# First layer of a graph kernel: VectorE copies one bank of three tiles of eleven in place of one whole tile

## The chip, the cores and the metric

One core of one Trainium2 chip. The metric is the device time of one execution in microseconds (us); lower is better. Before the change it is 3283.41 us, the median of 3 runs (3280.99 to 3286.66).

## The reference, cut to what matters

A graph of 12500 nodes and 212500 edges, 32 features a node. The first layer is a normalised sum over neighbours, the second builds messages with weights from an MLP on the edge features; a layer norm follows each.

```python
def _L0_gnn_ref(edge_index, x):            # first layer
    row, col = edge_index
    deg = segment_sum(ones, col)
    dinv = where(deg > 0, rsqrt(maximum(deg, 1)), 0)
    return segment_sum(x[row] * (dinv[row] * dinv[col])[:, None], col)
...
x = _layernorm(x + _L0_gnn_ref(edge_index, x))
x = _layernorm(x + _L1_gnn_ref(x, edge_index, edge_attr_4, edge_attr_32, ...))   # second layer
```

## The kernel before, in words

The edges are sorted by their target node and cut into tiles of 128 edges, 1664 tiles in all. The first layer treats them in two ways at once.

**Gathered chunks.** 49 chunks of 16 tiles (784 tiles) are fetched from a table in HBM by indirect DMAs of GpSimd (POOL in the profile), one instruction a tile (`gather_rows`, L567). When a chunk has landed, TensorE sums it into the target nodes with 16 matmuls (`window_sums`, L771), for which VectorE has made one-hot matrices (`one_hots`, L1206). The chunks have two buffers. POOL waits for the chunk two before it to be summed and, four tiles at a time, for a pace count that TensorE raises as it goes (`s_pace`, L578); its sequencer meets these waits ahead of the gathers that it has already handed to its engine.

**Counted units.** 80 units of 11 tiles (880 tiles) need no gather. For each tile VectorE makes two one-hot operands (`spread_tile`, L1338 and L1340), TensorE counts with 3 matmuls into 3 banks of PSUM how often each node is a source (`count_tile`, L831), and the 3 x 363 counts are copied to bf16 in SBUF (`evict`: L636 on ScalarE, L1347 on VectorE). After a unit's 11 tiles TensorE multiplies the counts with the whole node table, 98 matmuls spread over the next unit (`apply_counts`, L846); ScalarE takes the result out (`take_rows`, L645), TensorE places it (`place_unit`, L857) and VectorE adds it (`add_unit`, L1375).

The ring of counts in PSUM has two places of three banks each, so tile i + 2 can be counted when tile i has been copied. The one-hot operands have 5 buffers (`KR`), so VectorE runs up to 5 tiles ahead. Every engine has its work written out in a fixed order: TensorE's `turn(u)` counts the 11 tiles of unit u, applies unit u - 1 between them, sums the chunks due in this unit after tile 7 and turns finished sums to rows (`sums_to_rows`, L818) after tile 4 where a group of nodes is complete (7 groups, g in `groups_at`). VectorE's loop makes the operands of tile t and then copies the tile made four steps earlier, if it is one of its own:

```python
DVE_TILES = (5,)
...
made = u * UT + t - (KR - 1)
if 0 <= made < DT and made % UT in DVE_TILES:
    evict(made // UT, made % UT)
```

Behind that in the same step come, by t: adds of gathered sums (t = 1), one-hots of a chunk (t = 4), add of a unit (t = 6), placing (t = 8), and, where a group is complete, the norm of its rows (t = 9, L1269 to L1292).

The second layer begins when the first layer's last rows are in HBM; the change leaves it as it is.

Of the kernel before, what the change touches and what calls it, by code (L numbers as in the profile page):

```python
# [22 lines left out]
TWIN = 11  # L23
# [3 lines left out]
UPP = 8  # L27
DVE_TILES = (5,)
CPP = 5
# [22 lines left out]
def gnn_program(nc, x_d, src_d, dst_d, first_d, efT_d, sh_d, w1_d, b1_d, w2_d, si_d, out_d):  # L52
# [33 lines left out]
    def dve_evicts(i):  # L86
        return len(DVE_TILES) * (i // UT) + sum(t < i % UT for t in DVE_TILES)

    def act_evicts(i):
        return i - dve_evicts(i)  # L90

# [57 lines left out]
    with ctx:  # L149
# [451 lines left out]
        def _(act):  # L601
# [26 lines left out]
            def evict(u, t):  # L628
                i = u * UT + t
                act.wait_ge(s_count, i + 1)  # L630
                if t == 0 and u == 1:
                    act.wait_ge(s_low_part, 1)
                elif t == 0 and u >= 2:
                    act.wait_ge(s_evict, act_evicts(UT * (u - 1)))
                    act.wait_ge(s_apply, u - 1)
                act.activation(counts[u % 2][:, :, t * TWIN:(t + 1) * TWIN].rearrange("p (r h) w -> p r h w", r=RANGES),  # L636
                               ps_ring[i % 2].rearrange("p r (h w) -> p r h w", w=TWIN),
                               ACT.Copy).then_inc(s_evict, 1)

# [18 lines left out]
            for u in range(U + 1):  # L658
                for t in range(UT if u < U else 0):
                    if u == 0 and t == 2:  # L660
                        middle_part()
                    if t not in DVE_TILES:
                        evict(u, t)
                if u >= 1:
                    take_rows(u - 1)
                if u in groups_at and groups_at[u] < NG - 1:
                    deviations(0, groups_at[u])
# [46 lines left out]
        def _(pe):  # L714
# [108 lines left out]
            def count_tile(i):  # L823
                pe.wait_ge(s_spread, i + 1)
                if i >= 2:
                    if (i - 2) % UT in DVE_TILES:
                        pe.wait_ge(s_evict_d, dve_evicts(i - 1))
                    else:
                        pe.wait_ge(s_evict, act_evicts(i - 1))
                for r in range(RANGES):  # L830
# [165 lines left out]
        def _(dve):  # L996
# [345 lines left out]
            def evict(u, t):  # L1342
                i = u * UT + t
                dve.wait_ge(s_count, i + 1)
                if u >= 2:
                    dve.wait_ge(s_apply, u - 1)
                dve.tensor_copy(counts[u % 2][:, :, t * TWIN:(t + 1) * TWIN].rearrange("p (r h) w -> p r h w", r=RANGES),  # L1347
                                ps_ring[i % 2].rearrange("p r (h w) -> p r h w", w=TWIN)).then_inc(s_evict_d, 1)

# [317 lines left out]
```

## Time and profile before

| | |
|---|---|
| median of 3 runs | 3283.41 us (3280.99 to 3286.66) |
| the profiled execution | span 3285.1 us from its first to its last instruction |
| busy share | VectorE (DVE) 88%, TensorE matmuls (PE) 78%, POOL 73%, ScalarE (ACT) 39% |
| first layer's gathers on POOL | from 82.09 to 1142.54 us |
| second layer's gathers | from 1171.41 us on |

The profiled execution shows no time around its span, and its span lies among the three timed runs, so sums can be made against the span and carried over to the median. The busy shares are means over two layers with different limits: the change touches the first alone, a third of the span, and is to be judged by what is waited for there.

### The profile page before, as it was taken

Reading aid. Unit: us, or ns where it says so; the run is one execution under the profiler, and the core shown is the slowest. Engines: PE = TensorE matmul, PEld = TensorE weight load, DVE = VectorE, ACT = ScalarE, POOL = GpSimd, SP = SyncE. Lnnn points to the kernel's source line nnn. Section 1 sums busy time; section 2 is a strip of 40 time slices with the busy share of each in tenths; the row PEclk is TensorE's granted clock in tenths of the full one; section 3 lists DMA queues with packets and bytes.
Section 4 is the critical chain, followed back from the end, with each engine's and each line's share of the span. In section 5 each row is a group of like instructions: output and inputs, shape, how many; then the busy total and the mean of one; then the engine's idle time right before and its main releaser. Section 6 shows DMA issues by size and latency. Waiting matters only on the chain.

```text
span 3285.1 us, 48226 instructions
## 1 busy us (share of the span) xinstructions
PE 2565.3 (78%) x16782; PEld 1518.9 (46%) x16782; DVE 2879.4 (88%) x5078; ACT 1266.1 (39%) x1963; POOL 2396.7 (73%) x2477
## 2 busy tenths in 40 slices
PE   5788898988888867777777777777777777777776
PEld 4566676666666643333333333333333334333333
DVE  7777887878777749999999999999999999999997
ACT  3788887888888821111111111111111111111111
POOL 1777777777777747777777777777777777777775
PEclk7899999999999978899988988989888888888898
DMA  3111111111111111111111111111111111111112
GB/s 79 45 20 20 20 20 20 20 19 20 20 20 20 30 30 28 28 28 29 31 28 28 29 28 28 28 28 28 29 31 28 28 28 28 29 28 28 29 32 37
DMA packets 169490, 93.10 MB, mean 28 GB/s; under 512 B 112489, under 2 KB 155305, under 8 KB 169129
## 3 DMA queue, kind: packets, MB, share of 16 engines
q0 software_dynamic: 78336, 46.43, 9.5%
q1 hardware_dynamic: 90921, 43.61, 5.4%
q8 instruction: 141, 2.31, 0.3%
q14 instruction: 92, 0.75, 0.1%
HBM read 82.64 MB, written 7.22 MB: 27 GB/s over the span
## 4 chain that ended last, share of the span: by engine, by line
POOL 33%; DVE 27%; PE 16%; issue 15%; ACT 7%; DMA 1%; DVEq 1%; POOLq 0%; SPq 0%; ACTq 0%
POOL gathered L567 33%; DVE stage L1536 9%; PE ps L831 7%; ACT room L636 7%; DVE prod_all L1526 5%; PE ps L846 4%; DVE prod_all L1520 4%; DVE gathered L1206 2%; DVE stage L1510 1%; DVE stage L1506 1%; DVE prod_all L1340 1%; PE ps L771 1%; PE ps L818 1%; PE ps L738 1%; DVE stage L1545 1%
## 5 line engine op out<-in xcount | busy, mean ns | idle before, releaser
L567 POOL DMA_INDIRECT gathered<-x_table,idx x1664 | 1573.2, 945 | 542.1 <-issue 501.3
L636 ACT ACTIVATE room<-ps 128x1089 bf16<-128x1089 f32 x800 | 881.9, 1204 | 177.7 <-PE ps L831 177.3
L567 POOL DMA_INDIRECT gathered<-split_table,efT_all x752 | 770.8, 1025 | 240.1 <-issue 226.4
L952 PE MATMUL ps<-w2t,hT 128*128 128x512 f32 x1664 | 881.6, 656 | 17.8 <-ACT hT L687 17.8
L1536 DVE TENSOR_REDUCE stage<-prod_all 128x192 f32<-128x1536 f32 x416 | 725.7, 1745 | 3.2
L831 PE MATMUL ps<-prod_all,lane 128*128 128x363 bf16 x2640 | 568.6, 325 | 110.1 <-ACT room L636 66.0
L952 PEld LDWEIGHTS ps<-w2t,hT 128*128 128x128 f32 x1664 | 346.0, 214 | 376.6 <-issue 247.0
L687 ACT ACTIVATE hT<-ps,b 128x512 f32<-128x512 f32 x208 | 142.9, 687 | 886.5 <-PE ps L940 886.5
L846 PE MATMUL ps<-stage,room 128*128 128x96 bf16 x7840 | 472.0, 208 | 0.0
L846 PEld LDWEIGHTS ps<-stage,room 128*128 128x128 bf16 x7840 | 426.7, 99 | 81.3 <-issue 3.2
L940 PE MATMUL ps<-efT_all,w 128*128 128x512 f32 x416 | 265.4, 725 | 241.4 <-DMA sh<-in_sh 240.9
L1340 DVE TENSOR_SCALAR prod_all<-near_lanes,key 128x1092 bf16<-128x1092 f16 x880 | 448.7, 510 | 0.0
L1520 DVE TENSOR_TENSOR prod_all<-ps,stage 128x768 f32<-128x768 f32 x416 | 398.2, 957 | 49.7 <-PE ps L952 35.3
L695 ACT ACTIVATE stage<-gathered 128x64 f32<-128x64 f32 x416 | 104.8, 252 | 836.6 <-DMA gathered<-x_table,idx 836.5
L947 PE MATMUL ps<-b2p,ones_b 128*128 128x512 bf16 x832 | 292.1, 438 | 161.8 <-DVE prod_all L1526 161.1
L1526 DVE TENSOR_TENSOR prod_all<-ps,stage 128x768 f32<-128x768 f32 x416 | 393.7, 946 | 0.0
L1338 DVE TENSOR_SCALAR lane<-low_lanes,low 128x129 bf16<-128x129 f16 x880 | 246.3, 280 | 131.5 <-PE ps L831 126.0
L784 PEld LDWEIGHTS ps<-gathered,stage 128*128 128x128 f32 x1664 | 239.6, 192 | 205.8 <-DVE stage L1545 130.9
L784 PE MATMUL ps<-gathered,stage 128*128 128x152 f32 x1664 | 258.0, 299 | 90.6 <-DVE stage L1545 90.6
L831 PEld LDWEIGHTS ps<-prod_all,lane 128*128 128x128 bf16 x2640 | 205.7, 99 | 241.8 <-DVE prod_all L1340 116.1
L947 PEld LDWEIGHTS ps<-b2p,ones_b 128*128 128x128 bf16 x832 | 75.8, 106 | 428.9 <-DVE prod_all L1526 296.8
L940 PEld LDWEIGHTS ps<-efT_all,w 128*128 128x128 f32 x416 | 80.7, 217 | 305.1 <-DMA sh<-in_sh 254.1
(156 smaller groups left out, 1560.0 us busy)
## 6 DMA issues: line engine op xcount, KB each, us to landing
efT_all<-in_efT SPq DMA_DIRECT2D x104, 256.0 KB
gathered<-x_table,idx POOLq DMA_INDIRECT x1664, 2.4
gathered<-split_table,efT_all POOLq DMA_INDIRECT x752
sh<-in_sh SPq DMA_DIRECT2D x104, 32.0 KB
split_table<-stage SPq DMA_DIRECT2D x1, 2352.0 KB, 7.3
idx<-in_src SPq DMA_DIRECT2D x104, 8.0 KB, 1.6
scaled_x_table<-room SPq DMA_DIRECT2D x2, 784.0 KB, 3.4
x_table<-x_sb SPq DMA_DIRECT2D x7, 224.0 KB, 4.5
```

The lines of the kernel that those rows point to most:

```text
L567: pool.indirect_dma_start(to, None, table, bass.IndirectOffsetOnAxis(ap=at, axis=0)).then_inc(landed, 16)
L636: act.activation(counts[u % 2][:, :, t * TWIN:(t + 1) * TWIN].rearrange("p (r h) w -> p r h w", r=RANGES), ps_ring[i % 2].rearrange("p r ( ...
L784: mm = pe.matmul(ps_pair, msg[k][:, SPC * t:SPC * (t + 1), :].rearrange("p s f -> p (s f)"), oh[1][k][:, t::TPS, :], start=(t == 0), stop= ...
L831: mm = pe.matmul(ps_ring[i % 2][:, r, :], ohlow[:, i % LR, 0:P], spread[i % KR][:, r * RW:(r + 1) * RW], start=True, stop=True)
L846: mm = pe.matmul(ps_dense, counts[u % 2][:, h, :], table[:, h, :], start=(h == 0), stop=(h == NP - 1))
L940: pe.matmul(ps_h2, w1[:, 2 * m:2 * m + 2, :].rearrange("p g h -> p (g h)"), efT[k], start=True, stop=True).then_inc(s_h, 1)
L947: pe.matmul(ps_bank[j % 2][v], ones_b[:], b2p[:].rearrange("p h f -> p (h f)"), start=True, stop=False)
L952: mm = pe.matmul(ps_bank[j % 2][v], hT[j // 2][:, t * P:(t + 1) * P], w2t[:].rearrange("p h c o i -> p (h c o i)"), start=False, stop=True)
L1340: dve.tensor_scalar(spread[i % KR], near_lanes[:], key[:, i:i + 1], None, ALU.is_equal).then_inc(s_spread, 1)
L1520: dve.tensor_tensor(prod[b][:, :, 0:3], ps_w[b][:, :, 0:3 * MUL * MUL].rearrange("p t (c o i) -> p t c o i", c=3, o=MUL), feat[k][:, cut]. ...
L1526: dve.tensor_tensor(prod[b][:, :, 3:6], ps_w[b][:, :, 3 * MUL * MUL:].rearrange("p t (o i) -> p t o i", o=MUL).unsqueeze(2) .to_broadcast( ...
L1536: dve.tensor_reduce(msg[k][:, TPG * j:TPG * (j + 1), 2 * MUL:DM], prod[j % 2].rearrange("p t c o i -> p t (c o) i"), AX_X, ALU.add).then_i ...
```

## The change

ScalarE now takes part in every tile. For tiles 2, 5 and 8 of the 11 it copies the first two banks (66 x 11 counts) and VectorE the third (33 x 11); before, VectorE copied all three banks of tile 5, and ScalarE those of the other ten. TensorE waits for both copies where there are two.

```diff
-DVE_TILES = (5,)
+DVE_TILES = (2, 5, 8)
+ACT_RANGES = 2
...
     def act_evicts(i):
-        return i - dve_evicts(i)
+        return i
+
+    def evicted(places, ring, ranges):
+        cut = slice(ranges.start * HR, ranges.stop * HR)
+        return (places[:, cut, :].rearrange("p (r h) w -> p r h w", r=ranges.stop - ranges.start),
+                ring[:, ranges, :].rearrange("p r (h w) -> p r h w", w=TWIN))
...
-                act.activation(counts[u % 2][:, :, t * TWIN:(t + 1) * TWIN].rearrange("p (r h) w -> p r h w", r=RANGES),
-                               ps_ring[i % 2].rearrange("p r (h w) -> p r h w", w=TWIN),
-                               ACT.Copy).then_inc(s_evict, 1)
+                to, of = evicted(counts[u % 2][:, :, t * TWIN:(t + 1) * TWIN], ps_ring[i % 2],
+                                 slice(0, ACT_RANGES if t in DVE_TILES else RANGES))
+                act.activation(to, of, ACT.Copy).then_inc(s_evict, 1)
...
-                    if t not in DVE_TILES:
-                        evict(u, t)
+                    evict(u, t)
...
                     if (i - 2) % UT in DVE_TILES:
                         pe.wait_ge(s_evict_d, dve_evicts(i - 1))
-                    else:
-                        pe.wait_ge(s_evict, act_evicts(i - 1))
+                    pe.wait_ge(s_evict, act_evicts(i - 1))
...
-                dve.tensor_copy(counts[u % 2][:, :, t * TWIN:(t + 1) * TWIN].rearrange("p (r h) w -> p r h w", r=RANGES),
-                                ps_ring[i % 2].rearrange("p r (h w) -> p r h w", w=TWIN)).then_inc(s_evict_d, 1)
+                to, of = evicted(counts[u % 2][:, :, t * TWIN:(t + 1) * TWIN], ps_ring[i % 2], slice(ACT_RANGES, RANGES))
+                dve.tensor_copy(to, of).then_inc(s_evict_d, 1)
```

On ScalarE, the end of a unit and the next unit of eleven tiles before (`room` is the buffer of counts, `ps` PSUM, `rows_u` what `take_rows` writes, `std` the deviations of a complete group of nodes):

```order
L645 ACTIVATE rows_u<-ps 128x96
L636 ACTIVATE room<-ps 128x99x11 x10
L645 ACTIVATE rows_u<-ps 128x96
L650 ACTIVATE std<-var,eps 128x14
L636 ACTIVATE room<-ps 128x99x11 x10
```

and one unit now (the code has moved down by some lines, L636 is L644 and L645 is L651):

```order
L644 ACTIVATE room<-ps 128x99x11 x2
L644 ACTIVATE room<-ps 128x66x11
L644 ACTIVATE room<-ps 128x99x11 x2
L644 ACTIVATE room<-ps 128x66x11
L644 ACTIVATE room<-ps 128x99x11 x2
L644 ACTIVATE room<-ps 128x66x11
L644 ACTIVATE room<-ps 128x99x11 x2
L651 ACTIVATE rows_u<-ps 128x96
```

Ten copies of three banks became eight of three banks and three of two.

On VectorE, the end of a unit in which a group of nodes is complete and the start of the next, before (L1338 and L1340 make a tile's operands, L1269 to L1292 are the norm of the group's rows):

```order
L1347 CAST room<-ps 128x99x11
L1269 TENSOR_TENSOR z_row<-ps,dinv 128x448
L1271 TENSOR_TENSOR z_row<-z_row,x_sb 128x448
L1279 TENSOR_REDUCE mean<-z_row 128x14
L1283 SCALAR_TENSOR_TENSOR z_row<-mean,z_row 128x448
L1288 TENSOR_TENSOR z_sq<-z_row 128x448
L1292 TENSOR_REDUCE var<-z_sq 128x14
L1338 TENSOR_SCALAR lane<-low_lanes,low 128x129
L1340 TENSOR_SCALAR prod_all<-near_lanes,key 128x1092
L1338 TENSOR_SCALAR lane<-low_lanes,low 128x129
L1340 TENSOR_SCALAR prod_all<-near_lanes,key 128x1092
```

and now (L1347 is L1352, L1338 and L1340 are L1342 and L1344):

```order
L1352 CAST room<-ps 128x33x11
L1273 TENSOR_TENSOR z_row<-ps,dinv 128x448
...
L1296 TENSOR_REDUCE var<-z_sq 128x14
L1342 TENSOR_SCALAR lane<-low_lanes,low 128x129
L1344 TENSOR_SCALAR prod_all<-near_lanes,key 128x1092
L1342 TENSOR_SCALAR lane<-low_lanes,low 128x129
L1344 TENSOR_SCALAR prod_all<-near_lanes,key 128x1092
L1342 TENSOR_SCALAR lane<-low_lanes,low 128x129
L1344 TENSOR_SCALAR prod_all<-near_lanes,key 128x1092
L1352 CAST room<-ps 128x33x11
```

The copy of tile 5 ahead of the norm shrank from three banks to one; the copy of tile 8's third bank now stands behind the norm and behind the operands of tile 10 and of the next unit's tiles 0 and 1.

## Rows read from the trace of the kernel before

**Rows 1.** Stretch of the first layer's gathers: busy us (x instructions) by engine, clock, DMA.

```profile
core 0: us, PE busy (x) PEld busy (x) DVE busy (x) ACT busy (x) POOL busy (x), PEclk, DMA share, GB/s
82.09:1142.54 1060.45, 919.93 (x11469) 695.50 (x11468) 830.86 (x2185) 880.50 (x881) 810.88 (x784) 0.96 0.13 22
```

**Rows 2.** POOL in order of time: first gather, last gather, first of second layer.

```profile
start us, us, engine line op out<-in xcount [idle before <-releaser]
82.09 3.77 POOL L567 DMA_INDIRECT gathered<-scaled_x_table,efT_all  x1 [10.85 <-DMA scaled_x_table<-room]
...
1141.60 0.94 POOL L567 DMA_INDIRECT gathered<-split_table,efT_all  x1 [0.30 <-issue]
1171.41 0.94 POOL L567 DMA_INDIRECT gathered<-x_table,idx  x1 [28.87 <-DMA x_table<-x_sb]
```

**Rows 3.** Groups by line, 80 to 1150 us: busy, mean ns, idle before.

```profile
L636 ACT ACTIVATE room<-ps 128x1089 bf16<-128x1089 f32 x800 | 881.9, 1204 | 177.7 <-PE ps L831 177.3
L567 POOL DMA_INDIRECT gathered<-split_table,efT_all x752 | 770.8, 1025 | 240.1 <-issue 226.4 <-PE ps L846 13.4 <-PE ps L771 0.3
L1347 DVE CAST room<-ps 128x1089 bf16<-128x1089 f32 x80 | 103.4, 1293 | 44.8 <-PE ps L831 44.8
L771 PE MATMUL ps<-gathered 128*96 128x76 bf16 x752 | 43.8, 219 | 35.6 <-DMA gathered<-split_table,efT_all 35.6
L645 ACT ACTIVATE rows_u<-ps 128x96 f32<-128x96 f32 x79 | 20.6, 261 | 0.0
L771 PE MATMUL ps<-gathered 128*32 128x76 f32 x64 | 4.6, 230 | 1.5 <-DMA gathered<-scaled_x_table,efT_all 1.5
L1269 DVE TENSOR_TENSOR z_row<-ps,dinv 128x448 f32<-128x448 f32 x6 | 3.7, 614 | 0.0
```

**Rows 4.** Groups by line, POOL in the second layer, 1170 us to the end.

```profile
L567 POOL DMA_INDIRECT gathered<-x_table,idx x1664 | 1573.2, 945 | 542.1 <-issue 501.3 <-DMA x_table<-x_sb 28.9 <-DVE stage L1510 9.1
```

**Rows 5.** POOL's last gather of chunk 43 and TensorE's sum of it, in order of time.

```profile
1035.58 1.20 POOL L567 DMA_INDIRECT gathered<-split_table,efT_all  x1 [0.30 <-issue]
...
1038.34 0.91 PE L771 MATMUL ps<-gathered 128*96 128x76 bf16 x16 [2.21 <-DMA gathered<-split_table,efT_all]
```

**Rows 6.** TensorE at the end of the counted units, in order of time.

```profile
1146.45 2.63 PE L846 MATMUL ps<-stage,room 128*128 128x96 bf16 x58
1148.91 0.88 PE L771 MATMUL ps<-gathered 128*96 128x76 bf16 x16
1149.62 1.87 PE L846 MATMUL ps<-stage,room 128*128 128x96 bf16 x40
```

**Rows 7.** ScalarE over two units, in order of time.

```profile
1097.67 0.26 ACT L645 ACTIVATE rows_u<-ps 128x96 f32<-128x96 f32 x1
1097.78 5.53 ACT L636 ACTIVATE room<-ps 128x1089 bf16<-128x1089 f32 x5
1104.13 2.13 ACT L636 ACTIVATE room<-ps 128x1089 bf16<-128x1089 f32 x2 [0.81 <-PE ps L831]
1106.78 3.43 ACT L636 ACTIVATE room<-ps 128x1089 bf16<-128x1089 f32 x3 [0.52 <-PE ps L831]
1110.04 0.26 ACT L645 ACTIVATE rows_u<-ps 128x96 f32<-128x96 f32 x1
1110.15 5.55 ACT L636 ACTIVATE room<-ps 128x1089 bf16<-128x1089 f32 x5
1116.51 5.44 ACT L636 ACTIVATE room<-ps 128x1089 bf16<-128x1089 f32 x5 [0.81 <-PE ps L831]
1121.77 0.27 ACT L645 ACTIVATE rows_u<-ps 128x96 f32<-128x96 f32 x1
```

**Rows 8.** TensorE, counting and applying without a wait, in order of time.

```profile
1130.21 0.63 PE L831 MATMUL ps<-prod_all,lane 128*128 128x363 bf16 x3
1130.68 0.59 PE L846 MATMUL ps<-stage,room 128*128 128x96 bf16 x10
1131.11 0.63 PE L831 MATMUL ps<-prod_all,lane 128*128 128x363 bf16 x3
```

**Rows 9.** VectorE around a group's norm, in order of time, and TensorE's wait behind it.

```profile
1077.36 1.29 DVE L1347 CAST room<-ps 128x1089 bf16<-128x1089 f32 x1 [3.25 <-PE ps L831]
1078.56 0.61 DVE L1269 TENSOR_TENSOR z_row<-ps,dinv 128x448 f32<-128x448 f32 x1
...
1082.38 0.28 DVE L1338 TENSOR_SCALAR lane<-low_lanes,low 128x129 bf16<-128x129 f16 x1
...
1082.98 0.28 DVE L1338 TENSOR_SCALAR lane<-low_lanes,low 128x129 bf16<-128x129 f16 x1
...
1083.12 0.64 PE L831 MATMUL ps<-prod_all,lane 128*128 128x363 bf16 x3 [1.39 <-DVE prod_all L1340]
```

**Rows 10.** A gather under VectorE's one-hots, and one under its copy, in order of time.

```profile
618.22 1.41 DVE L1206 TENSOR_TENSOR gathered<-rel_b,near_lanes 128x1216 bf16<-128x1216 bf16 x1
618.34 2.11 POOL L567 DMA_INDIRECT gathered<-split_table,efT_all  x1 [0.30 <-issue]
...
1103.07 1.29 DVE L1347 CAST room<-ps 128x1089 bf16<-128x1089 f32 x1 [0.31 <-PE ps L831]
1103.33 0.94 POOL L567 DMA_INDIRECT gathered<-split_table,efT_all  x1 [0.30 <-issue]
```

**Rows 11.** First and last of the 19 gathers that took 2.10 or 2.11 us.

```profile
182.53 2.10 POOL L567 DMA_INDIRECT gathered<-split_table,efT_all  x1 [0.30 <-issue]
...
1028.11 2.11 POOL L567 DMA_INDIRECT gathered<-split_table,efT_all  x1 [0.30 <-issue]
```

## Prediction

> **What bounds the kernel now.** The change lies in the first layer, so the first view is the table of stretches for the time of that layer's gathers. It ends late on every engine: in 1060.5 us TensorE is busy 919.9, ScalarE 880.5, VectorE 830.9 and GpSimd 810.9 [rows 1]. ScalarE seems close to the bound, and its copies out of PSUM are its largest group, 800 of them, with 177.7 us of waits for TensorE [rows 3]. Read alone, this says that lighter copies shorten the layer.
>
> The second view is GpSimd's own time line. It begins its first gather at 82.09 and its last, the 784th, at 1141.60 us, ending at 1142.54; then it waits 28.87 us for the second layer's table [rows 2]. Between these, each gather is followed by a gap that its row gives as 0.30 us of issue, and the second layer's 1664 gathers, over another table, have the same form: 945 ns busy, 301 ns of issue per gather (501.3 / 1664) [rows 2, 4]. Busy time and 783 gaps fill the stretch: 810.9 + 783 x 0.319 = 1060.5 [rows 1], where 0.319 is the group's 240.1 / 752 [rows 3]. So GpSimd does not stop for TensorE in 1060 us, although its sequencer has waits for TensorE's pace in its program: what it has been handed covers them. The rows that put the gap down to TensorE carry the same 0.30 and sum to 13.7 us [rows 3].
>
> The third view is the group of the sums over gathered chunks. TensorE sat idle 35.6 + 1.5 = 37.1 us in front of them, for the gathers' data [rows 3]. So TensorE, ScalarE and VectorE together are a little faster than the gathers, run ahead, and are held by a chunk that hasn't landed: 37.1 us over 80 units, 0.46 us a unit. The layer is bound by GpSimd's gathers, and the counting has that much in hand. Where they meet at the end decides what a faster counting can still give. A sum over a chunk can start 2.76 us after the start of the chunk's last gather: 1035.58 to 1038.34, where TensorE had waited 2.21 [rows 5]. By the same distance the last chunk could be summed at 1141.60 + 2.76 = 1144.4. It was summed at 1148.91, with TensorE working up to it [rows 2, 6]. So 4.5 us at the end are the counting's, and the rest of the layer is GpSimd's.
>
> **The change, part by part.** *ScalarE's work.* Five copies of three banks in a row take 5.55 us, 1.11 apart [rows 7]. A copy of two banks is not in the trace. From below it costs two thirds, 0.74; from above I draw a line through the 96 columns of `take_rows` (261 ns [rows 3]) and the 1089 of 1.11 us: 0.855 ns a column, so 0.261 + 630 x 0.855 = 0.80. I take 0.78, nearer the line, as a part of each instruction does not shrink. The Trainium skill ("ScalarE: Activation LUTs", What ACT_TABLE_LOAD costs) gives an ACTIVATE with immediates 186 ns and 0.833 ns a column, of which neighbours overlap 93 ns; by it a row of full copies would stand 1.00 apart, which the trace's 1.11 exceeds, and two banks would cost 0.70: 240 x 0.08 = 19 us less ScalarE time over the layer, with the same bound.
>
> Ten full copies (11.1) become eight full and three of two banks: 8.88 + 3 x 0.78 = 11.22. ScalarE's own work hardly changes. What goes is its wait once a unit: while VectorE copies tile 5 alone, ScalarE stands 0.81 us [rows 7]. A unit without a chunk takes 1121.77 - 1110.04 = 11.73 us [rows 7], namely 11.1 + 0.81 less some overlap. Without the wait it is 11.22 + 0.11 for `rows_u` (the copies begin 1110.15 - 1110.04 behind it) = 11.33. TensorE can follow: counting and applying a tile without waits takes 0.90 us (1130.21 to 1131.11 [rows 8]), so only the short copies, at 0.78, would find it slower, and a full copy beside each makes up for that. If it doesn't, the three tiles go at 0.90: 8.88 + 2.70 + 0.11 = 11.69, nothing gained. So a unit gains 0 to 0.5 us; I take 0.35. The other wait, 0.52 us beside a chunk's sum [rows 7], stays.
>
> *VectorE's work.* One bank is 363 columns. Between a third of the whole copy, 431 ns, and a line through the 448 columns of the norm's first instruction (614 ns) and the whole copy (1293 ns [rows 3]), which gives 524 ns, I take 0.52. Three cost 1.57 in place of 1.29, 0.28 us a unit or 22 us over the layer. They are covered: VectorE is idle 230 us of the stretch [rows 1], it runs up to five tiles ahead, and the copy waits for the same count as the operands behind it. It ends at count + 0.52, before ScalarE's 0.78 on the same tile, so TensorE's second wait costs nothing where VectorE is not behind. If that cover goes, each copy delays the ring by its whole length.
>
> *The place where VectorE is behind* is the norm of a group, six times within the counting. Before, the norm began at 1078.56 behind the whole copy, the operands of tile 10 at 1082.38, those of the next tile 0.60 later, and TensorE counted tile 10 at 1083.12, after 1.39 of waiting [rows 9]. Now the norm starts 0.77 earlier (1.29 - 0.52), but tile 10's count needs tile 8's third bank, behind the norm and three pairs of operands: 1082.38 - 0.77 + 3 x 0.60 + 0.52 = 1083.93, and the count begins some 0.1 after that, at about 1084.0. Each norm costs the counting 0.9 us more, 5 us in six; what is late next is the applying of unit u, and then the pace, both ahead of GpSimd by the time in hand.
>
> *GpSimd.* No gather is added or moved. What a gather costs above its least (0.94) is VectorE's doing: under the one-hots of a chunk, 1.41 us long, one lasted 2.11 [rows 10]. The excess over the layer is (1025 - 945) x 752 = 60 us [rows 3, 4]; 19 gathers of 2.10 or 2.11 us are 22 of it [rows 11]. There are 47 such one-hots, and their number stays; which moment of a gather they meet is set by when VectorE comes to them, and that shifts. From below, none meets a gather fully: -22; from above all 47 do: 28 x 1.17 = +33 us. Neither is likely, since the meeting changes from chunk to chunk; a swing of eight hits, 9 us, is what I allow, and I take -1, as the hits have no reason to become more and I see them already at 40%.
>
> **The sum.** The counting gains 80 x 0.35 - 5 = 23 us in all, and nearly all of it turns into more waiting for gathers. At the end, TensorE last waited at 1038.34, in unit 71 [rows 5], and met the last chunk in unit 80: nine units gain 3.1, one norm takes 0.9, so the last chunk is summed 2.2 us earlier, of 4.5 possible. With -1 for the gathers: -3.2 us. Against the span: 3285.1 - 3.2 = 3281.9; carried to the median, 3283.4 - 3.2 = 3280.2.
>
> **The rivals.** *The counting is the bound after all* (chance 0.06). Then the 80 units' 23 to 35 us come off, some 3254 us. ScalarE's 880 busy us and its 177 us of waits speak for it; GpSimd's unbroken row of gathers against.
>
> *The gathers meet VectorE less* (0.24). The counting now waits for more chunks and so starts again more often in step with a landed gather. If eight to twelve of the 19 full hits go, 9 to 14 us come off with the 2 at the end: 3267 to 3272. *They meet it more* (0.09): as many more hits, 3290 to 3295. The 19 of 47 show that both are open.
>
> *VectorE is late with the third bank* (0.06), slower. If a copy starts only when ScalarE's has ended, three copies add 3 x 0.52 and the wait gone returns 0.4: 1.2 us a unit, 93 in all, less the 37.1 in hand: about +56, 3339 us. It decides from 0.46 us a unit on, what the counting has in hand; below that it is not seen. For it: VectorE's fixed order and its added copies behind one-hots and adds; against: 230 us idle.
>
> *The copies stop the gathers* (0.03), slower. If a copy by VectorE held a gather up as the one-hots do, 240 copies of 0.52 would each meet the moment with a chance of 0.52 / 1.34 (a gather and its gap, 1.025 + 0.319 [rows 3]) and cost 0.26: 240 x 0.39 x 0.26 = 24 us, 3307. The trace speaks against it: a gather that ran wholly under a whole copy took 0.94, its least [rows 10]. The Trainium skill ("SBUF — State Buffer", Who interferes with whom) counts copy and cast among VectorE's instructions that can lock GpSimd out while it writes descriptors. [...]
>
> **How the numbers follow.** My forecast, bound by gathers and a few us gained at the end, has 0.52. It gives 3275 to 3285, most likely 3280. The bound between change and none is 0.2%, 6.6 us, about what a measurement of this kernel can tell from no change: below 3276.8 is faster, above 3290 slower. Faster: 0.06 + 0.24 = 0.30, where the forecast's few edge cases and the lesser part of that rival cancel. Slower: 0.09 + 0.06 + 0.03, less some of the first that stays under 3290: 0.15. Same: 0.55. The range of 8 in 10 holds the forecast and most of both kinds of meeting: 3268 to 3290; the counting as bound, the late copies and the stopped gathers stay out.
>
> **What would show it.** Right: GpSimd's gathers in an unbroken row with gaps of 0.30, the last one within 10 us of 1141.6; TensorE's idle time for gathered data up from 37 to about 60 us; ScalarE's wait of 0.81 gone from the unit; copies of 0.7 to 0.8 and 0.52; the last chunk summed 2.8 to 5 us after its last gather. Wrong: gaps on GpSimd above 0.30 that name TensorE, or idle time for gathered data that falls (the counting has become slower), or gathers with another mean than 1.00 to 1.05 us.

## The result, and the profile after

The change made the kernel slower: 3301.95 us, median of 4 runs (3296.88 to 3305.63), against 3285.03 (3280.99 to 3290.64) for the kernel before, also 4 runs. The ratio is 1.0048, with a 95% interval of 1.0033 to 1.0063. The forecast was 3280.2, at most 3290.

The profiled execution of after has a span of 3298.0 us, 12.9 more than before. First its table of stretches, over the time of the first layer's gathers (busy us by engine, times number of instructions; it answers to [rows 1]):

```profile
core 0: us, PE busy (x) PEld busy (x) DVE busy (x) ACT busy (x) POOL busy (x), PEclk, DMA share, GB/s
82.27:1165.81 1083.54, 912.68 (x11507) 699.96 (x11506) 821.40 (x2345) 890.28 (x965) 831.43 (x784) 0.94 0.13 22
```

The stretch is 23.1 us longer, and GpSimd is 20.5 us busier with the same 784 gathers; TensorE and VectorE are less busy in it. The granted clock is 0.94 where it was 0.96. Then the groups by line, 80 to 1170 us (busy, mean ns of one, idle before; they answer to [rows 3]; L573 was L567, L644 was L636, L1352 was L1347, L776 was L771):

```profile
L573 POOL DMA_INDIRECT gathered<-split_table,efT_all x752 | 793.0, 1055 | 242.6 <-issue 233.8 <-PE ps L850 8.5 <-PE ps L776 0.3
L644 ACT ACTIVATE room<-ps 128x1089 bf16<-128x1089 f32 x640 | 705.8, 1163 | 41.7 <-PE ps L835 25.3
L1344 DVE TENSOR_SCALAR prod_all<-near_lanes,key 128x1092 bf16<-128x1092 f16 x878 | 439.0, 500 | 0.0
L644 ACT ACTIVATE room<-ps 128x726 bf16<-128x726 f32 x240 | 218.4, 910 | 148.9 <-PE ps L835 148.9
L1352 DVE CAST room<-ps 128x363 bf16<-128x363 f32 x240 | 133.5, 556 | 193.5 <-PE ps L835 191.6
L1210 DVE TENSOR_TENSOR gathered<-rel_b,near_lanes 128x1216 bf16<-128x1216 bf16 x47 | 66.5, 1414 | 0.0
L776 PE MATMUL ps<-gathered 128*96 128x76 bf16 x752 | 49.2, 231 | 86.9 <-DMA gathered<-split_table,efT_all 86.9
```

and VectorE's wide operands and one-hots in the kernel before, which [rows 3] doesn't have:

```profile
L1340 DVE TENSOR_SCALAR prod_all<-near_lanes,key 128x1092 bf16<-128x1092 f16 x877 | 447.2, 510 | 0.0
L1206 DVE TENSOR_TENSOR gathered<-rel_b,near_lanes 128x1216 bf16<-128x1216 bf16 x47 | 66.4, 1412 | 0.0
```

A gather takes 1055 ns where it took 1025, and the idle time ahead of the group is the same 0.32 us a gather: GpSimd still goes from gather to gather, and no wait for an engine that the profile names is longer than 0.30 us. The mean of 0.32 hides six longer gaps, one behind every 112th gather, in both kernels. They take 12.8 us together before and 15.3 now, and the profile names no cause for them; here is one of before and one of now:

```profile
241.27 0.95 POOL L567 DMA_INDIRECT gathered<-split_table,efT_all  x1 [2.29 <-issue]
...
862.20 0.96 POOL L573 DMA_INDIRECT gathered<-split_table,efT_all  x1 [3.26 <-issue]
```

TensorE waits 86.9 us for gathered data instead of 35.6. What the counts gained is there, as waiting. The end of the stage, in order of time (start, us, engine and line, idle before), for POOL and for TensorE (as [rows 2, 6]):

```profile
1164.86 0.94 POOL L573 DMA_INDIRECT gathered<-split_table,efT_all  x1 [0.30 <-issue]
1190.66 0.94 POOL L573 DMA_INDIRECT gathered<-x_table,idx  x1 [24.85 <-DMA x_table<-x_sb]
...
1168.08 0.88 PE L776 MATMUL ps<-gathered 128*96 128x76 bf16 x16
```

The last gather starts 23.3 us later than before, and the last chunk is summed 3.2 us behind it (7.3 before), so the sums end 19.2 us later; the rest of the kernel took 6 us less in this execution, which leaves 12.9 in the span.

Two of the long gathers, with VectorE's instructions beside them, in order of time:

```profile
123.41 0.50 DVE L1344 TENSOR_SCALAR prod_all<-near_lanes,key 128x1092 bf16<-128x1092 f16 x1
123.57 1.15 POOL L573 DMA_INDIRECT gathered<-scaled_x_table,efT_all  x1 [0.30 <-issue]
124.25 0.54 DVE L1352 CAST room<-ps 128x363 bf16<-128x363 f32 x1 [0.35 <-PE ps L835]
...
205.15 2.23 POOL L573 DMA_INDIRECT gathered<-split_table,efT_all  x1 [0.30 <-issue]
205.15 1.42 DVE L1210 TENSOR_TENSOR gathered<-rel_b,near_lanes 128x1216 bf16<-128x1216 bf16 x1
```

The first ends at 124.72, 0.81 us after the wide operand instruction (123.41 + 0.50 = 123.91); the second at 207.38, 0.81 after the one-hots (206.57). The copy at 124.25 lies beside the end of a gather and adds nothing. A wide operand that begins just after a gather's start doesn't hold it, as in the kernel before:

```profile
307.35 0.94 POOL L567 DMA_INDIRECT gathered<-split_table,efT_all  x1 [0.30 <-issue]
307.39 0.49 DVE L1340 TENSOR_SCALAR prod_all<-near_lanes,key 128x1092 bf16<-128x1092 f16 x1
```

That gives a way to sort the loss. A gather that takes its least, 0.945 us, has 0.82 us left about 0.12 us after its start: that is its sensitive moment. For each gather from the fourth on I took the instruction that VectorE has in progress 0.115 us after the gather's start (of two that overlap, the later), and summed what the gather takes above 0.945 us. I call this the held-up time; moments from 0.10 to 0.13 us give the same sums within 0.5 us:

| held up under (us) | before | after |
|---|---|---|
| one-hots (49 and 48 gathers) | 35.5 | 41.1 |
| wide operands (275 and 287) | 18.1 | 38.2 |
| copies out of PSUM (78 and 76) | 0.1 | -0.1 |
| all else | 8.5 | 8.1 |
| sum | 62.2 | 87.3 |

Of these 25.1 us more the first three gathers give back 4.6 (831.43 - 810.88 - 25.1), and the gaps add 2.5 (23.09 - 20.55), all of it in the six long ones: 23 us, as the stretch says. Four fifths of the 25.1 are the wide operands, whose number and length are nearly what they were.

### The profile page after: what moved, and what is told of

Same layout as the page of the kernel before. It is cut to its first block, busy times and chain, and to the rows that moved or that the text cites. A ratio compares the mean times of both kernels' runs of the same rounds, so it can differ in the third digit from the quotient of the medians.

```text
span 3298.0 us, 48622 instructions
## 1 busy us (share of the span) xinstructions
PE 2549.4 (77%) x16782; PEld 1513.4 (46%) x16782; DVE 2870.2 (87%) x5238; ACT 1275.1 (39%) x2043; POOL 2416.5 (73%) x2477
## 4 chain that ended last, share of the span: by engine, by line
POOL 40%; DVE 26%; issue 18%; PE 11%; ACT 2%; DMA 1%; DVEq 1%; POOLq 0%; SPq 0%; ACTq 0%
POOL gathered L573 40%; DVE stage L1540 9%; DVE prod_all L1530 5%; PE ps L835 4%; DVE prod_all L1524 4%; PE ps L850 3%; ACT room L644 2%; DVE gathered L1210 2%; DVE stage L1514 1%; DVE stage L1510 1%; DMA gathered<-split_table,efT_all 1%; PE ps L743 1%; PE ps L776 1%; DVE stage L1549 1%; PE ps L823 1%
## 5 line engine op out<-in xcount | busy, mean ns | idle before, releaser
L573 POOL DMA_INDIRECT gathered<-x_table,idx x1664 | 1572.4, 945 | 533.2 <-issue 502.6
L573 POOL DMA_INDIRECT gathered<-split_table,efT_all x752 | 793.0, 1055 | 242.6 <-issue 233.8
L644 ACT ACTIVATE room<-ps 128x1089 bf16<-128x1089 f32 (+1 forms) x880 | 888.1, 1094 | 190.6 <-PE ps L835 174.2
L1344 DVE TENSOR_SCALAR prod_all<-near_lanes,key 128x1092 bf16<-128x1092 f16 x880 | 440.0, 500 | 0.0
L1352 DVE CAST room<-ps 128x363 bf16<-128x363 f32 x240 | 133.5, 556 | 193.5 <-PE ps L835 191.6
L1342 DVE TENSOR_SCALAR lane<-low_lanes,low 128x129 bf16<-128x129 f16 x880 | 242.7, 276 | 40.2 <-PE ps L835 36.8
```

The lines of the kernel that those rows point to most:

```text
L573: pool.indirect_dma_start(to, None, table, bass.IndirectOffsetOnAxis(ap=at, axis=0)).then_inc(landed, 16)
L644: act.activation(to, of, ACT.Copy).then_inc(s_evict, 1)
L1344: dve.tensor_scalar(spread[i % KR], near_lanes[:], key[:, i:i + 1], None, ALU.is_equal).then_inc(s_spread, 1)
```

## The experiments

**Theories.** One: the gathers bound the stage, and VectorE's instructions hold them up more than before, because they fall at other moments of the gathers. Two: the counting has become slower, by its second wait or by VectorE's late third bank. Three: VectorE's added copies hold up the gathers. Ratios below are to runs of the kernel before on the same chip; its medians there were 3286.6 to 3287.8 us.

**Fewer gathers.** In the kernel before and in the changed one, POOL skips 12 of 16 gathers of each chunk from the fifth on (the waits count what is left), so TensorE sums old rows there and the gathers can't be the bound.

```diff
                 for t in range(TPC):
+                    if n >= 4 and t % QUARTER:
+                        continue
...
```

> The kernel before, with 12 of the 16 gathers of each chunk from the fifth chunk on left out (the sums then read rows of earlier chunks, so the output isn't the reference's). It times the counting without the gathers' bound. Theory 1 (the first layer is bound by GpSimd's gathers, and the changed kernel's gathers are held up more by VectorE): the 37 us for which TensorE waited for gathered data go, and nothing else, 3250 us (3240 to 3258). Theory 2 (the counting is the bound and got slower by its second wait): 3278 or more, since leaving gathers out does nothing. Theory 3 (the copies out of PSUM hold the gathers up) as theory 1.

> The changed kernel with the same gathers left out. Theory 1: the 87 us for which TensorE waited for gathered data go; 3302 - 87 = 3215 us (3205 to 3228), about 30 us below the kernel before with the same gathers left out: the counting alone became faster. Theory 2: not below the kernel before with the same gathers left out, by theory 2 some 15 us above it. Theory 3 as theory 1.

Measured: 3234.47 us (ratio 0.9845, 0.9829 to 0.9862) and 3206.93 (0.9757, 0.9743 to 0.9771). TensorE's sums hardly wait for gathered data any more (groups by line, 80 to 1170 us, first the kernel before, then the changed one):

```profile
L776 PE MATMUL ps<-gathered 128*96 128x76 bf16 x752 | 40.9, 212 | 2.2 <-DMA gathered<-split_table,efT_all 2.2
L781 PE MATMUL ps<-gathered 128*96 128x76 bf16 x752 | 41.5, 214 | 5.5 <-DMA gathered<-split_table,efT_all 5.5
```

The first time is 6 us below what theory one gave it, the second within. With the gathers out of the way the changed kernel is 27.5 us faster, 0.34 us a unit. Theory two falls. The change does what it does to the copies, and what it loses, it loses at the gathers.

**One-hots in four parts, back to back.**

```diff
-                dve.tensor_tensor(oh_b[k] ..., ALU.is_equal).then_inc(s_oh[layer], 1)
+                for v in range(parts):                       # 4 for the chunks of the loop
+                    cut = slice(v * step, (v + 1) * step)
+                    ins = dve.tensor_tensor(to[:, cut], ..., ALU.is_equal)
+                ins.then_inc(s_oh[layer], 1)
```

> The kernel before, with each chunk's one-hots made by four instructions of 4 tiles in place of one of 16. Theory 1: a gather can be held up by 0.4 us at most in place of 1.3, its excess under one-hots falls from 35 us to about 10; 25 us less for the gathers, but the counting has only 37 us in hand and VectorE gets 47 x 3 starts more (some 8 us): 3262 us (3252 to 3275). Theory 2 (the counting is the bound): 3285 to 3292, no gain. Theory 3: as theory 1 for the one-hots.

> The changed kernel with the same split of the one-hots. Theory 1: the excess under one-hots falls from 41 us to about 10, and the counting has 87 us in hand; 3302 - 31 = 3271 us (3258 to 3283), if the operands' share of the excess (46 us) stays. Theory 2: 3302 to 3310. Theory 3 (240 copies hold the gathers up): the one-hots' share goes, the rest stays: 3271 too, with the excess of gathers beside copies above 20 us.

Measured: 3266.74 us (0.9938, 0.9925 to 0.9951) and 3306.34 (1.0062, 1.0050 to 1.0074): as expected in the kernel before, a miss by 35 us in the changed one. Its time is the one that theory two gave, but its one-hots held gathers up for 47.1 us, where theory one had reckoned with about 10. Its time line shows why (x4 are the four parts):

```profile
380.23 2.44 POOL L573 DMA_INDIRECT gathered<-split_table,efT_all  x1 [0.31 <-issue]
380.23 1.62 DVE L1215 TENSOR_TENSOR gathered<-rel_b,near_lanes 128x304 bf16<-128x304 bf16 x4
```

The gather starts with the first part and ends 0.82 us after the fourth: parts without a gap held it like one instruction. In the kernel before, a gather that started 0.12 us behind the first part got in after it and took 1.16.

**One tile alone.** `DVE_TILES = (5,)` in the changed kernel, a third of the change.

> The changed kernel with VectorE's one-bank copy on one tile of eleven (the sixth, as before) instead of three; ScalarE copies two banks there and three elsewhere. Theory (VectorE's operand instructions come to start a quarter of a microsecond ahead of the gathers' sensitive moment because three copies a unit tie them to the counts): with one copy the held-up time of the gathers stays near that of before, 60 to 72 us, and the kernel takes 3280 to 3293 us. Rival (a tile copied by two engines is itself the cost, by the second wait that TensorE and VectorE get): 3297 us or more, with waits of TensorE for gathered data near 87 us. Second rival (the number of VectorE's copies out of PSUM counts, each holding up a gather): the time falls by two thirds of what was lost, to 3291 us, and gathers under copies are the long ones.

Measured: 3300.22 us (1.0042, 1.0028 to 1.0056), held-up time 77.2 us, mean gather 1041 ns; TensorE waited 56.3 us for gathered data. The time is that of the first rival, TensorE's waits (near 87 us) are not. The theory missed both the time and the held-up time of 60 to 72. The held-up time lies between the two kernels, 15 us above the one before, of which the wide operands are 10 (28.2 us against 18.1). So the gathers are held up more with one copy a unit as well, and that three copies are the reason isn't shown.

**One-hots in four parts, one at each of four steps.** The same four instructions at t = 4, 5, 6, 7 of the unit.

> The kernel before with each chunk's one-hots (from the third chunk on) made by four instructions of four tiles, one at each of four successive steps of the unit, with operand instructions between them. Theory (a gather that meets an instruction of VectorE at its sensitive moment waits for the end of that instruction, or of the chain of instructions that follow it without a gap): a part holds a gather up by 0.35 us at most, four parts a chunk come to about 0.35 us instead of 0.73, so about 18 us less: 3267 us (3258 to 3276), about as with four parts back to back. Rival (what the one-hots leave, the operands take): 3280 us or more.

> The same four parts at four successive steps, in the changed kernel. With the parts back to back it gained nothing, and its trace shows gathers of up to 2.44 us that start with the first part and end 0.82 us after the end of the fourth. Theory: apart from each other the parts can't add up, the one-hots' held-up time falls from 41 us to about 16, and the kernel takes 3277 us (3268 to 3288). Rival (in the changed kernel the gathers' loss goes over to other instructions whatever is done to the one-hots, since VectorE and the gathers have come into step): 3297 us or more.

Measured: 3279.1 us (0.9981, 0.997 to 0.9992) and 3336.14 (1.0155, 1.0136 to 1.0174), a miss in both; in the changed kernel the rival's 3297 or more came true, in the kernel before the time lies 1 us below the rival's 3280. The one-hots' held-up time did fall, to 13.2 and 11.4 us, but the wide operands' rose to 38.1 and 71.5, and another 27.4 in the changed kernel came under narrow operands with wide ones behind them. VectorE, in its time line, on a gather of 2.64 us:

```profile
256.99 0.27 DVE L1352 TENSOR_SCALAR lane<-low_lanes,low 128x129 bf16<-128x129 f16 x1
257.04 2.64 POOL L573 DMA_INDIRECT gathered<-split_table,efT_all  x1 [0.30 <-issue]
257.18 0.49 DVE L1354 TENSOR_SCALAR prod_all<-near_lanes,key 128x1092 bf16<-128x1092 f16 x1
257.58 0.27 DVE L1352 TENSOR_SCALAR lane<-low_lanes,low 128x129 bf16<-128x129 f16 x1
257.78 0.49 DVE L1354 TENSOR_SCALAR prod_all<-near_lanes,key 128x1092 bf16<-128x1092 f16 x1
258.19 0.27 DVE L1352 TENSOR_SCALAR lane<-low_lanes,low 128x129 bf16<-128x129 f16 x1
258.38 0.49 DVE L1354 TENSOR_SCALAR prod_all<-near_lanes,key 128x1092 bf16<-128x1092 f16 x1
```

It ends at 259.68, 0.81 us after the third wide one: where VectorE catches up and makes several tiles' operands in a run, the gather stands for the whole run, with the narrow instructions between not letting it in.

**The operands in the other order.** No work is added or taken away.

```diff
-                dve.tensor_scalar(ohlow[...], low_lanes[:, :, 0:43], low[:, i:i + 1], ...).then_inc(s_ohlow, 1)
                 dve.tensor_scalar(spread[i % KR], near_lanes[:], key[:, i:i + 1], ...).then_inc(s_spread, 1)
+                dve.tensor_scalar(ohlow[...], low_lanes[:, :, 0:43], low[:, i:i + 1], ...).then_inc(s_ohlow, 1)
...
-                pe.wait_ge(s_spread, i + 1)
+                pe.wait_ge(s_ohlow, i + 1)
```

> The changed kernel with the two instructions of VectorE's operands in the other order: the wide one (near_lanes against key, 0.50 us) first, then the narrow one (low_lanes, 0.19 us), and TensorE waits for the second. If the counts fix the place of VectorE's instructions against the gathers, the wide ones start 0.19 us earlier against the sensitive moment, 0.06 to 0.21 us ahead of it instead of 0.25 to 0.40, where the traces show next to no hold-up: the operands' held-up time falls from 38 us to about 15, and the kernel takes 3280 us (3272 to 3290). If the gathers themselves bring VectorE's instructions into step (an instruction that waits for a gather starts when that lets it), the order moves nothing: 3297 to 3307 us.

> The kernel before with the wide instruction of VectorE's operands ahead of the narrow one, as was tried in the changed kernel. It removes no work and no wait. Theory (the time follows from where VectorE's wide instructions fall against the gathers, not from how much work there is): the wide one now comes straight behind the one-hots, and a gather that waits for the one-hots waits 0.5 us longer; the operands' own share may go either way by 10 us: 3285 to 3305 us, with the time following the last gather's end. Rival (the order matters only with three copies by VectorE in a unit): 3281 to 3289 us, and the mean of a gather within 5 ns of before's.

Measured: 3288.99 us (1.0013, 1.0002 to 1.0023) for the changed kernel, within the range that was given if the counts fix VectorE's place, and outside the other; but the wide operands' held-up time fell to 24.0 us only, not to about 15. For the kernel before 3260.24 (0.9916, 0.99 to 0.9933), outside what either side expected: the operands came to 14.0 us and the one-hots fell from 35.5 to 19.0. That two instructions change places is worth 26 us there, more than the whole change.

**Other tiles.** The same copies at other tiles of the unit: VectorE's whole copy on tile 4 or 6 in the kernel before, its one-bank copies on tiles 1, 4, 7 or 3, 6, 9 in the changed one.

> The kernel before with VectorE's whole-tile copy moved from the sixth tile of a unit to the fifth. Same instructions, same waits. If the place of VectorE's work against the gathers decides: anywhere from 3262 to 3300 us, with the time following the end of the last gather. If only the work decides: 3281 to 3290 us.

> The kernel before with VectorE's whole-tile copy moved from the sixth tile of a unit to the seventh. If the place decides: anywhere from 3262 to 3300 us, and not equal to the run with the fifth tile within 4 us. If only the work decides: 3281 to 3290 us.

> The changed kernel with VectorE's one-bank copies on the second, fifth and eighth tile of a unit instead of the third, sixth and ninth. If three copies as such cost the gathers 25 us: 3297 to 3308 us. If the place decides: anywhere from 3270 to 3310 us, with the operands' held-up time off from 38 us by 8 us or more.

> The changed kernel with VectorE's one-bank copies on the fourth, seventh and tenth tile of a unit. If three copies as such cost the gathers 25 us: 3297 to 3308 us. If the place decides: anywhere from 3270 to 3310 us, and not equal to the run with the second, fifth and eighth tile within 4 us.

Measured: 3283.78 us (0.9987, 0.9973 to 1.0) and 3291.88 (1.0013, 1.0002 to 1.0023); 3270.09 (0.9941, 0.9922 to 0.996) and 3302.42 (1.0038, 1.0025 to 1.0052). The changed kernel covers 32 us by its choice of tiles, from 14 us below to 10 us above the three placements of one whole copy. The whole copy on tile 4 lies in both of its ranges and settles nothing; on tile 6 it is 8 us slower than on tile 4 and 2 us above what the work alone would give. So three copies as such don't cost the gathers 25 us; on tiles 2, 5, 8 and on 3, 6, 9 they do, on 1, 4, 7 not. With tiles 1, 4 and 7 the held-up time is 54.2 us, the one-hots 22.8 of it: two gathers under one-hots take over 2.05 us there, 20 in the kernel as changed. Its stretch:

```profile
core 0: us, PE busy (x) PEld busy (x) DVE busy (x) ACT busy (x) POOL busy (x), PEclk, DMA share, GB/s
82.10:1130.90 1048.80, 900.04 (x11477) 688.58 (x11478) 836.50 (x2345) 897.94 (x962) 799.59 (x784) 0.97 0.14 22
```

and its gathers in the groups by line, 80 to 1200 us:

```profile
L573 POOL DMA_INDIRECT gathered<-split_table,efT_all x752 | 760.8, 1012 | 239.3 <-issue 220.7 <-PE ps L850 14.0 <-PE ps L776 4.6
```

**One-hots in another form.** Sixteen narrow compares a chunk, in the form of the narrow operand (rows of odd length), in place of the one wide instruction with two inputs from SBUF.

```diff
...
+                    dve.tensor_copy(rel_f[:, k], rel_b[:, a:a + TPC]).then_inc(s_rel_f, 1)
+                    dve.wait_ge(s_rel_f, n)
+                    for t in range(TPC):
+                        part = dve.tensor_scalar(oh_b[k][:, t], span_lanes[:, :, 0:SW // 4], rel_f[:, k, t:t + 1], None, ALU.is_equal)
+                    part.then_inc(s_oh[layer], 1)
...
```

> The kernel before with each chunk's one-hots (from the third chunk on) made by sixteen narrow compares of lanes with one number a partition, 128x76 each, in the form of L1338 (lanes in rows of odd length, 19 used), after a copy of sixteen numbers; no gather of the traces was seen to wait for L1338 alone. Same place in the program, about 2.3 us of VectorE a chunk instead of 1.41. Theory (the gathers are the bound, and 35 us of it are gathers that wait for the wide one-hots): the one-hots' held-up time nearly goes, the end of the last gather comes 25 to 35 us earlier, and the kernel takes 3256 us (3248 to 3268). Rival (a gather that meets VectorE waits until VectorE has a gap, whatever the form): 3285 us or more, since VectorE is busy 0.9 us longer a chunk.

> The same sixteen narrow compares in the changed kernel, where gathers wait 41 us for the one-hots. Theory: the one-hots' held-up time nearly goes, the operands' stays near 38 us, and the kernel takes 3265 us (3255 to 3280). Rival (VectorE stops for 2.3 us, then makes the operands of three tiles in a run, which hold a gather up for their whole run, as with the four parts apart from each other): 3300 us or more.

Measured: 3249.53 us (0.9889, 0.9872 to 0.9905) and 3262.52 (0.9932, 0.9914 to 0.995), both as expected: 36 to 39 us less, where the one-hots had held up 35.5 and 41.1. Of the first, VectorE and POOL in order of time (x16 are the compares):

```profile
143.48 2.50 DVE L1213 TENSOR_SCALAR gathered<-lane,rel_f 128x76 bf16<-128x76 bf16 x16
143.75 0.94 POOL L570 DMA_INDIRECT gathered<-split_table,efT_all  x1 [0.30 <-issue]
...
145.00 0.94 POOL L570 DMA_INDIRECT gathered<-split_table,efT_all  x1 [0.30 <-issue]
```

and its groups by line, 80 to 1200 us:

```profile
L570 POOL DMA_INDIRECT gathered<-split_table,efT_all x752 | 733.5, 975 | 239.4 <-issue 228.1 <-PE ps L849 10.4 <-PE ps L774 0.9
L774 PE MATMUL ps<-gathered 128*96 128x76 bf16 (+1 forms) x816 | 45.8, 214 | 7.3 <-DMA gathered<-split_table,efT_all 6.1 <-DMA gathered<-scaled_x_table,efT_all 1.2
```

VectorE works 2.50 us on a chunk's one-hots where it worked 1.41, two gathers under it take their least, and TensorE's wait for gathered data is down from 37.1 to 7.3 us: counting and gathers are nearly level here. The gathers still follow each other as before, and the last sum starts 9.9 us behind the last gather. It beats both kernels, by 36 and 52 us.

**The same compares, four at each of four steps,** in the kernel before and in the changed one with tiles 1, 4, 7.

> The kernel before with each chunk's one-hots made by the sixteen narrow compares, four at each of four successive steps of the unit. If VectorE's block of 2.3 us held the counts up, this takes less than the 3250 us of the one block: 3238 to 3247 us. If the counts are held up by something else: 3248 us or more.

> The changed kernel with its copies on the second, fifth and eighth tile of a unit, and the sixteen narrow compares, four at each of four successive steps. If the gathers alone spoiled the change, its shorter copies now show: 10 to 25 us below the kernel before with the same compares, 3218 to 3235 us. If three copies cost VectorE more than the counts gain: no lower than that kernel, 3240 us or more.

Measured: 3247.8 us (0.9879, 0.9861 to 0.9898) and 3296.45 (1.0027, 1.0013 to 1.0041). The first lies on the edge between its two ranges and settles nothing. The second is a miss by 60 us, on the side of its rival: its held-up time is 74.5 us, and single gathers of up to 3.77 us stand while VectorE works through four wide operands and a copy in a row. The compares themselves hold up 5.7 us of this; 25.6 lie under wide operands and 26.0 under narrow operands, the longest with wide ones right behind them. That the compares, spread over four steps, lengthen VectorE's runs of operands is a reading of this trace and was not tested apart. What the shorter copies are worth with the gathers out of the way is so shown by the runs with fewer gathers alone.

**All of them together.** Taken over the 17 kernels that keep all the gathers, this is the busy time of the 752 gathers over the split table (group by line) and the time:

| kernel | gathers (us) | time (us) |
|---|---|---|
| compares in one block, before / changed | 733.5 / 744.5 | 3249.5 / 3262.5 |
| compares at four steps, before / changed, tiles 1, 4, 7 | 738.2 / 781.4 | 3247.8 / 3296.5 |
| order of operands, before / changed | 747.8 / 780.9 | 3260.2 / 3289.0 |
| parts back to back, before / changed | 755.8 / 793.7 | 3266.7 / 3306.3 |
| parts at four steps, before / changed | 765.6 / 824.1 | 3279.1 / 3336.1 |
| tiles 4 / 6, before | 769.1 / 780.1 | 3283.8 / 3291.9 |
| tiles 1, 4, 7 / 3, 6, 9, changed | 760.8 / 790.6 | 3270.1 / 3302.4 |
| one tile, changed | 782.6 | 3300.2 |
| the two kernels, before / changed | 770.8 / 793.0 | 3285.0 / 3302.0 |

A straight line by least squares, 2531.6 + 0.976 times the gathers, meets all 17 within 5.1 us. In these kernels, whatever was altered, the time goes with what the gathers take, to these 5 us.

## Why the prediction was wrong

**The bound: right.** GpSimd's gathers follow each other without a wait for TensorE in both kernels, and the line above has a slope of nearly one. The row isn't quite unbroken: the prediction read each gap as 0.30 us and took a mean of 0.319 for all, in which the six gaps of about 2 us are hidden.

**The copies: right.** The counting was to gain 23 us in all and gained 27.5 with the gathers thinned out; its parts, the 0.35 us that a unit was to gain and the 0.9 that a norm was to cost, were not measured one by one. VectorE's one-bank copy takes 0.556 us, 0.52 was forecast. ScalarE's two-bank copy takes 0.91 in its record, the full one 1.16; 0.78 was forecast as a distance between starts, which the trace doesn't isolate, since ScalarE now waits for TensorE ahead of these copies, 148.9 us in all. The gain turned into waiting, as said, but to 86.9 us and not to about 60: 37.1 + 27.5 + the 19.2 by which the last sum came later make 83.8.

**The end: right.** The last chunk was to be summed 2.8 to 5 us after its last gather, and was, 3.2.

**GpSimd, -1 us: the step that failed.** The last gather came 23.3 us later, not 1 us earlier. The term reckoned with the one-hots alone. Their part stayed within the swing of 9 us that it allowed: 35.5 us became 41.1, with 19 full hits before and 20 now, so for them the hits had indeed "no reason to become more". The wide operands stood in the sum at nothing. 18.1 of the some 60 us of excess were theirs already, from 275 gathers each held up little, to which no single long row points; now it is 38.2. That the bounds, -22 and +33, take in the 23.3 is luck, since they were worked out from the one-hots.

What changed under the wide operands is the moment. Of the gathers whose sensitive moment fell into one, 43% found it begun less than 0.1 us before (119 of 275, held up next to nothing) and 9% begun 0.25 to 0.4 us before; now 21% and 59% do (170 of 287, and 24.6 of the 38.2 us). The change gave VectorE three waits for a count in each unit where it had one, and what stands behind a copy can move with it. That this is what moved the operands isn't shown: with one copy a unit (the run with one tile) they still held up 28.2 us, and with three on tiles 1, 4, 7 25.8.

The term also took the meetings as drawn afresh in each chunk, so that they would average out. They repeat: 16 of the 48 one-hots of after start within 0.02 us of a gather, which then takes 2.22 to 2.24 us, 1.28 to 1.29 over its least. The 19 hits before, all of 2.10 or 2.11 us [rows 11], told as much. Two of the prediction's own signs caught the step: the last gather wasn't within 10 us of 1141.6, and the mean gather, 1.055 us, lies outside 1.00 to 1.05.

**The rivals.** "They meet it more" (0.09) had the direction right and the mechanism wrong: it added full hits on the one-hots, where the operands were it, and at 3290 to 3295 it was too cheap. The counting as bound and the late third bank are refuted by the runs with fewer gathers. The copies that stop the gathers gave 3307, the number nearest to the 3302, by luck. The trace refutes them for the kernel as changed: 76 gathers had their sensitive moment under a one-bank copy, with nothing held up. With tiles 3, 6, 9, 26 of 103 such gathers were held up, 3.6 us in all, each under a copy right behind a wide operand; which of the two held them isn't shown. The Trainium skill ("SBUF — State Buffer", Who interferes with whom) names tensor_scalar, beside copy and cast, among VectorE's instructions that can lock GpSimd out for as long as they run, if their operands meet its conditions. The prediction weighed that for the copies alone. The trace agrees with it for the wide operand, a tensor_scalar of 0.50 us that held up 38.2 us of gathers; the narrow one, a tensor_scalar too, held up next to nothing by itself, and whether it meets these conditions no run here shows.

**What stays open.** Which place of the copies is good could not be read from the kernel before. The runs show that the place decides, and that many of the meetings repeat from chunk to chunk; what fixes the distance between a count and a gather was not settled, and so neither was why tiles 1, 4, 7 are 32 us better than 2, 5, 8, nor what the six long gaps are.

## What to carry to other kernels

Where GpSimd's indirect DMAs bound a stage, an edit to VectorE's program can move them: here the exchange of two instructions moved the time by 26 us and the choice of tiles by 32, without a change in work. So a forecast of an edit on VectorE has to carry the whole of that swing, and one timing of one placement doesn't judge an idea. Sum what all the gathers take above their least by VectorE's instruction, the short hold-ups too, and then change the form of the instruction that holds them (36 us here, in the kernel before) before trying to time it better.

## What the runs showed of the hardware

- A gather is held up by what VectorE does about 0.1 us after its start, and mostly ends 0.81 to 0.82 us after the instruction, or the run of instructions, that held it: 1.15 us under a wide operand, 2.23 under one-hots, 2.44 under four parts, 2.64 under three pairs of operands. The longest, 3.77 us, ended 0.72 behind the fourth wide operand of a run that went on.
- A wide operand that began 0.25 to 0.4 us before that moment mostly holds the gather (by over 0.1 us in 19 of 24 cases before and 124 of 170 after), one that began 0.1 to 0.25 us before often does (49 of 84 and 39 of 41), one that began less than 0.1 us before hardly ever (0 of 119 and 2 of 59).
- VectorE's whole time on a piece of work isn't what counts: sixteen narrow compares, 2.50 us, let gathers pass in 0.94 us, where one instruction of 1.41 made them take up to 2.23 and four parts of it in a row (0.47 us each) up to 2.44. Whether it is the rows of odd length, the single input or the shortness of each compare (0.26 us) that lets them pass was not tested.
